# Division of attention contexts: row layout, transfers and stage entry of a macaron block

**Trace summary.** The page is one execution under the profiler, slowest core; times in us unless marked ns, Lnnn a source line. Parts: engine busy times, 40 slices in busy tenths (PEclk is TensorE's granted clock), DMA queues, the critical chain, the costliest instruction groups (busy, mean ns, idle before and its releaser), DMA issues.

```text
span 967.7 us, 25461 instructions
## 1 busy us (share of the span) xinstructions
PE 922.6 (95%) x8566; PEld 655.3 (68%) x8566; DVE 604.5 (62%) x2004; ACT 523.8 (54%) x981; POOL 342.0 (35%) x406
## 2 busy tenths in 40 slices
PE   2999999999978899999999999999999999999998
PEld 1556656566646688888788888878886666666664
DVE  6888888655665466666676666666654454455444
ACT  2566666455445465656556565556554555455453
POOL 7334335999811010111111010111103645654654
PEclk9999999999999999999999999999999999999999
DMA  8000000000014423344443422344400000000000
GB/s 216 19 0 0 0 0 1 0 0 0 0 35 100 99 57 69 83 87 87 87 87 65 85 64 63 70 87 87 89 2 1 22 22 11 22 22 11 22 22 22
DMA packets 41568, 43.85 MB, mean 45 GB/s; under 512 B 6976, under 2 KB 24896, under 8 KB 41536
## 3 DMA queue, kind: packets, MB, share of 16 engines
q1 hardware_dynamic: 39520, 42.95, 19.9%
q10 hardware_dynamic: 2016, 0.47, 0.3%
HBM read 5.58 MB, written 4.19 MB: 10 GB/s over the span
## 4 chain that ended last, share of the span: by engine, by line
PE 87%; DVE 7%; issue 2%; POOL 1%; SPq 1%; ACT 1%; DMA 1%; DVEq 0%; ACTq 0%; POOLq 0%
PE bank L1297 11%; PE bank L1208 11%; PE bank L1088 7%; PE bank L1089 7%; PE bank L1090 7%; PE bank L1121 6%; PE bank L1280 6%; PE bank L1162 5%; PE bank L1330 5%; PE bank L1308 4%; DVE aw L919 3%; PE bank L1083 3%; PE bank L1333 2%; DVE xn L769 2%; PE bank L1262 2%; PE bank L1096 2%
## 5 line engine op out<-in xcount | busy, mean ns | idle before, releaser
L591 POOL TENSOR_TENSOR var_eps<-mean_var,eps_tile 128x4 f32<-128x4 f32 x49 | 10.0, 205 | 496.8 <-DVE mean_var L720 496.8
L919 DVE TENSOR_TENSOR aw<-bank,causal 128x512 f32<-128x512 f32 x256 | 158.6, 682 | 9.0 <-PE bank L1297 8.2
L1297 PE MATMUL bank<-qf,kf 64*128 64x128 f32 x2048 | 132.8, 280 | 0.0
L1297 PEld LDWEIGHTS bank<-qf,kf 64*128 64x128 f32 x2048 | 120.5, 189 | 17.4 <-issue 10.4
L474 ACT COPY aw<-bank 128x512 f32<-128x512 f32 x128 | 68.7, 589 | 104.6 <-PE bank L1308 104.6
L466 ACT ACTIVATE qf<-bank 128x512 f32<-128x512 f32 x128 | 77.6, 606 | 48.4 <-PE bank L1280 48.4
L943 DVE SCALAR_TENSOR_TENSOR qk_low<-bank,bqk_sb,qk_high 128x512 fp32r<-128x512 f32 x32 | 24.0, 750 | 101.8 <-ACT qk_high L482 101.8
L657 POOL TENSOR_TENSOR ez_all<-two,z_all 128x32 f32 x16 | 86.8, 5452 | 1.0 <-DVE z_all L848 1.0
L607 POOL TENSOR_TENSOR ez<-two,z 128x32 f32<-128x32 f32 x16 | 86.9, 5429 | 0.4 <-DVE z L900 0.4
L1280 PE MATMUL bank<-qk_stack,proj_parts 128*128 128x512 f32 x256 | 76.5, 421 | 8.9 <-DVE aw L919 4.5
L1088 PE MATMUL bank<-xnTh,w1h_perturbed 128*128 128x512 f32 x128 | 84.3, 659 | 0.7 <-issue 0.7
(11 more groups left out here) (184 smaller groups left out, 1894.6 us busy)
## 6 DMA issues: line engine op xcount, KB each, us to landing
qk_stack<-qk_high SPq DMA_DIRECT2D x128, 128.0 KB, 2.4
qk_stack<-qk_low SPq DMA_DIRECT2D x128, 128.0 KB, 2.4
out_x<-x_all SPq DMA_DIRECT2D x16, 256.0 KB, 2.3
x_all<-in_L_attn_x SPq DMA_DIRECT2D x7, 512.0 KB, 7.1
w_clean<-in_L_ffn_W SPq DMA_DIRECT2D x2, 256.0 KB, 3.7
x_all<-in_L_attn_x SPq DMA_DIRECT2D x2, 256.0 KB, 6.1
abs_b_row<-in_L_ffn_b ACTq DMA_DIRECT2D x1, 256.0 KB, 4.2
proj_copies<-in_L_attn_proj SPq DMA_DIRECT2D x16, 8.0 KB
```

The costliest lines, as they stand in the source:

```text
L919: V.tensor_tensor(blocks, DIAG_BANK[b][e][:, :].rearrange("p (y k t) -> p y k t", y=2, k=2), causal[:, :].unsqueeze(1).unsqueeze(1).to_bro ...
L1297: last = mm(DIAG_BANK[b][e][:, at:at + P], k[rows, cols], q[rows, cols], start=True, stop=True)
```

**Timings so far.**

| What | us |
|---|---|
| Time, median of 3 runs (lowest, highest) | 970.1 (966.86, 970.34) |
| The profiled execution, its span | 969.58, 967.7 |
| Busy over the span: TensorE, VectorE, ScalarE, GpSimd | 922.6, 604.5, 523.8, 342.0 |
| Busy from 500 to 600 us, all in attention: TensorE, VectorE, ScalarE | 98.51, 63.36, 58.90 |
| Start of the normalised input's transposes in two tiles that follow each other | 502.47, 529.55 |
| VectorE: start and busy time of one step's four masks, start of the next step's | 513.28, 2.48, 520.14 |
| Last product of the perturbed stage, first feature product of attention | 283.75, 289.25 |

**Reference program.**

```python
# attention, 16 heads of D = 8, M = 64 features, chunks of 128 rows
q, k, v = split(layernorm(x) @ Wqkv.T + bqkv)
qp, kp = relu(q @ proj), relu(k @ proj)            # per head
aw = (qp @ kp.T) * tril(ones)                      # within a chunk
ctx = qp @ kv_state + aw @ v                       # kv_state: kp.T @ v of the chunks before
norm = qp @ k_state + aw.sum(-1)
out = ctx / (norm + 1e-6)
x = x + out.reshape(b, t, 128) @ Wout.T + bout

# feed-forward: an expert with clean weights and one with perturbed weights
x = x + 0.5 * (p_clean * ffn(h, W1, b1, W2, b2) + p_perturbed * ffn(h, W1p, b1p, W2p, b2p))
```

**Patch.** Values and ones now stand in alternate columns, so that contexts and sums come out of the product in alternate rows (value d of a head in row 2d, its sum in row 2d + 1, eight times over). ScalarE's copy of the contexts adds 1e-6 to the odd rows. Four transfers in each tile, with steps of two rows, bring the sums of both sets to one tile and the contexts to another, row against row; VectorE takes four reciprocals of 128x128 and multiplies; the quotient stands as the projection wants it, and `Wout`'s rows are placed to match. The three groups of transposes, the two divisions and one copy of before are gone. Both projections of q and k for tile i + 1 now run in steps 0 and 1 of tile i, from their own split tiles `anTh` and `anTl`; the value product and the quotient's projection run in step 2, the normalised input's transposes in step 3. At the entry of attention, the first tile's projections, values and transposes run inside the last two perturbed tiles, whose output banks change for it; the preparation of attention's weights on GpSimd moves into the clean stage, and two normalisations are taken earlier.

```diff
@@ SyncE: transfers
-                    row = (g // 2) * 2 * HG * D + (2 * j + g % 2) * D
-                    sp.dma_start(wout_p[row:row + D, :],
+                    row = j * VW + (g % 2) * 2 * D + g // 2
+                    sp.dma_start(wout_p[row:row + 2 * D - 1:2, :],
...
+            def place(i):
+                sp.wait_ge(ctxT_ready, SETS * (i + 1))
+                for o in range(SETS):
+                    sp.dma_start(den[o:P:2, :], ctxT[o][1:P:2, :]).then_inc(placed, 16)
+                    sp.dma_start(ctxv[o:P:2, :], ctxT[o][0:P:2, :]).then_inc(placed, 16)
...
+            def tile_moves(i, first=False):
+                if not first:
+                    place(i - 1)
                 for g in range(GROUPS):
+                    stack(i + 1, g)
@@ ScalarE
-            def ctx_copy(i, o):
+            def ctx_copy(i, o, first=False):
                 act.wait_ge(aw_used, GROUPS * i + 2 * (o + 1))
-                nc.scalar.copy(ctxT[o][:, :], C_BANK[:, :]).then_inc(ctxT_ready, 1)
-
-            def ctxn_copy(i, src=JOB_BANK):
-                act.wait_ge(ctxnT_psum, i + 1)
-                nc.scalar.copy(ctxnT[:, :], src[:, :]).then_inc(ctxnT_ready, 1)
+                if not first:
+                    act.wait_ge(placed, 16 * PLACES * i)
+                if not first and o == 1:
+                    act.wait_ge(ctxn_ready, i)
+                nc.scalar.activation(ctxT[o][:, :], C_BANK[:, :], ACT.Identity,
+                                     bias=delta_col[:, 0:1]).then_inc(ctxT_ready, 1)
@@ GpSimd, clean stage: the work of attention's weights moves in between its tiles
+            with pool.Fori(0, 3) as i:
+                clean_body(i)
...
+            with pool.Fori(3, 5) as i:
+                clean_body(i)
+            pool.wait_ge(proj_loaded, 16 * N_PROJ)
+            nc.gpsimd.tensor_copy(proj_parts[:, :], proj_copies[:, :]).then_inc(proj_rounded, 1)
...
@@ VectorE
-            def ctx_normalised(i, o, nth, first=False):
-                dve.wait_ge(ctok_psum, SETS * i + nth + 1)
...
+            def ctx_reciprocal(i, parts):
+                dve.wait_ge(placed, 16 * PLACES * (i + 1))
+                for k in parts:
+                    V.reciprocal(rden[:, k * P:(k + 1) * P], den[:, k * P:(k + 1) * P]).then_inc(den_step, 1)
+
+            def ctx_multiplied(i, n, first=False):
+                dve.wait_ge(den_step, n)
+                if not first:
+                    dve.wait_ge(attn_psum, i)
+                V.tensor_tensor(ctxnT[:, :], ctxv[:, :], rden[:, :], ALU.mult).then_inc(ctxn_ready, 1)
...
@@ VectorE, attn_body, as it is after
                 for g in range(GROUPS):
+                    if g < 2 and not last:
+                        qk_low(i + 1, g)
+                    if g == 2:
                         if not last:
                             values(i + 1, 1 - par)
+                        if not (first or second):
+                            attn_finished(i - 2, i - 2)
+                    if g == 3 and not last:
+                        if before_last:
+                            split_xnT(i + NT + 2)
                         else:
+                            split_xnT(i + NT + 2, anTh, anTl)
                     diag_masked(i, g, first)
                     if g == 0 and not last:
                         stats(i + NT + 2, following)
                     if g == 1 and not last:
                         dve.wait_ge(xnT_psum, i + NT + 2)
                         normalise(i + NT + 2, following)
+                    if g == 2 and not first:
+                        ctx_reciprocal(i - 1, (0, 1))
+                    if g == 3 and not first:
+                        ctx_reciprocal(i - 1, (2, 3))
+                        ctx_multiplied(i - 1, SUB * i, second)
@@ TensorE, perturbed_body (the last two tiles)
-                if last:
-                    xn_transposed(NT)
...
                     output(0)
+                    if before_last:
+                        xn_transposed(NT)
+                    if last:
+                        pe.wait_ge(qk_low_ready, 1)
+                        xn_transposed_after_values()
                     hidden(3)
                 output(1)
                 output(2)
-                if last:
+                if before_last:
                     pe.wait_ge(feat_w_ready, 2)
                     pe.wait_ge(xnT_split, NT + 1)
                     qk_projected(0, 0)
                 output(3)
-                if last:
-                    qk_projected(0, 1, DIAG_BANK[0][1])
+                if before_last:
+                    qk_projected(0, 1, CROSS_BANK[0])
@@ TensorE, attn_body
-            def ctx_transposed(i, o):
-                pe.wait_ge(ctxT_ready, SETS * i + o + 1)
                 for r in range(SUB):
-                    last = nc.tensor.transpose(X_BANK[:, r * P:(r + 1) * P], ctxT[o][:, r * P:(r + 1) * P],
-                                               ident[:, :])
-                last.then_inc(ctok_psum, 1)
-            def ctxn_transposed(i, dst=JOB_BANK):
...
-                    if g == 0 and not (first or second):
-                        projected(i - 2)
-                    if g == 1 and not last:
+                    if g == 2 and not last:
                         v_projected(i + 1)
-                    if g == 2 and not last:
+                    if g == 3 and not last:
                         xn_transposed(i + NT + 2, JOB_BANK)
-                    if g == 3 and not first:
-                        ctxn_transposed(i - 1)
...
+                    if g == 0 and not last:
+                        pe.wait_ge(xnT_split, i + NT + 2)
+                        pe.wait_ge(qk_low_ready, 2 * (i + 1))
+                        if not (first or second):
+                            pe.wait_ge(attn_added, i - 1)
+                        qk_projected(i + 1, 0)
+                    if g == 1 and not last:
                         pe.wait_ge(qk_low_ready, 2 * (i + 1) + 1)
                         qk_projected(i + 1, 1)
-                        ctx_transposed(i - 1, 1)
...
+                    if g == 2 and not (first or second):
...
+                        projected(i - 2)
...
                     scores(i, g, not (last and g == 3))
```

More of the change, by code:

```diff
@@ L62, in macaron_kernel @@
     COPIES = P // (HG * D)
+    PLACES = 2 * SETS
     VW = 32
@@ L330, in _, with stack @@
                 for j in range(HG):
-                    row = (g // 2) * 2 * HG * D + (2 * j + g % 2) * D
-                    sp.dma_start(wout_p[row:row + D, :],
+                    row = j * VW + (g % 2) * 2 * D + g // 2
+                    sp.dma_start(wout_p[row:row + 2 * D - 1:2, :],
                                  wout_t[(g * HG + j) * D:(g * HG + j + 1) * D, :]).then_inc(wout_placed, 16)
-            def stack(i, first):
-                sp.wait_ge(qk_low_ready, 2 * (i + 1))
-                for g in range(GROUPS):
[L340 to L349, removed]
+            def stack(i, g, first=False):
+                if g == 0:
+                    sp.wait_ge(qk_low_ready, 2 * (i + 1))
+                if not first:
+                    sp.wait_ge(feat_psum, 2 * PAIRS * (i - 1) + 4 * (g + 1))
+                for c in range(COPIES):
+                    sp.dma_start(qk_stack[c * HG * D:(c + 1) * HG * D, :, g, :].bitcast(F32),
+                                 qk_part[c % 2][g * HG * D:(g + 1) * HG * D, :, :].bitcast(F32)).then_inc(stacked[g], 16)
+            def place(i):
[3 more added lines that the diff above has]
+                    sp.dma_start(ctxv[o:P:2, :], ctxT[o][0:P:2, :]).then_inc(placed, 16)
+            for g in range(GROUPS):
+                stack(0, g, True)
+            def tile_moves(i, first=False):
+                if not first:
+                    place(i - 1)
+                for g in range(GROUPS):
+                    stack(i + 1, g)
+            tile_moves(0, first=True)
+            with sp.Fori(1, NT - 1) as i:
+                tile_moves(i)
+            place(NT - 2)
+            place(NT - 1)
             with sp.Fori(0, NT) as i:
@@ L465, in features @@
                             act.wait_ge(cross_psum, 2 * (GROUPS * i + g - 1))
+                        if first and g == 0 and y == 1 and a == 1:
+                            act.wait_ge(ytok_psum, 2 * NT)
                         nc.scalar.activation(dst[2 * (g % 2) + y][:, :], src[y][:, :], ACT.Relu).then_inc(feat_ready, 1)
@@ L504, in attn_body @@
                         features(i + 1, 0, False)
[L505 to L510, removed]
+                    if g < 2 and not last:
+                        qk_high(i + 1, g)
                     cross_copied(i, g, first)
                     if g == 0 and not first:
-                        ctx_copy(i - 1, 1)
+                        ctx_copy(i - 1, 1, second)
                     if g == 2:
-                        ctx_copy(i, 0)
+                        ctx_copy(i, 0, first)
             act.wait_ge(b_loaded, 16 * N_B)
@@ L537, in _ @@
```

(94 more changed lines are left out.)

236 lines of the change are left out of this document (103 added, 133 removed).

**Predicted.** TensorE, busy 98.51 of 100 us, was taken to set the attention stage's pace. From 970.1 us, gains of about 23, 5 and 8 (36 together) less some 2 us gave likeliest 935 us, range 924 to 951.

**Effect.** The kernel now needs 1.6% less time.

| | before | after |
|---|---|---|
| Median, us (lowest, highest; runs) | 969.44 (966.86, 970.34; 4) | 953.43 (949.54, 955.85; 4) |
| Ratio, 95% interval | | 0.9838 (0.9815 to 0.9862) |
| Profiled execution's span, us | 967.7 | 952.2 |

The change is faster by 16 us (969.44 less 953.43). Forecast were 35 us (970.1 less 935) and 935 us; the measured time lies 2.4 us above the range.

A forecast was written before the change was run, and what follows sets the result against it.

The forecast's parts named there:

- the forecast's terms (36 less 2): Attention stage: about 23 us of transposes, 5 of waits and 8 at the entry gained; some 2 us of cover lost.
- the entry: Entry of attention: stack transfers start during the last perturbed tiles, projections move away from them; 8 us of waits back.
- 1.48 us of transposes: Each attention tile: two context groups at 0.53 us and one quotient group at 0.42 leave TensorE, about 23 us over 16 tiles.
- a wait for the normalised input: Attention tiles: its transposes move one step later, freeing most of 6.7 us waited for VectorE, say 5 us.
- lost cover: In one step of attention, ScalarE's copies lose cover on TensorE, some 2 us in all.
- the condition that VectorE's and ScalarE's answers still come in time: Attention stage: work leaving TensorE's queue counts in full only if these engines' answers stay timely; 36 us gained.
- it fits: Behind a mask: two reciprocals and a 0.7 us product, at most 3.5 us, fit tightly in 4.4 us between mask groups.
- The way to the other side: Late transfers or reciprocals hold up masks; a 3.8 us stall in each of 15 tiles, 991 us; chance of slower 0.04.

**Why the prediction was wrong.**

The change made the kernel 16 us faster, 969.4 to 953.4 us, where 35 us were forecast. What went missing was lost by orders of work that the change itself made, mainly at the exit of the attention stage (9.6 us) and in its tiles (7.5 us from tile 2 to tile 14). By the profiles 15.5 us were gained for the 34 of the forecast's terms (36 less 2). Of the 18.5 us between them, 2.2 more were lost in the clean stage and 0.3 behind the exit; the entry and the last tile gave 1.0 us more than forecast. (The forecast's sum is rounded: 16 times 1.48 us are 23.7, not 23, and with that it comes to its 935 us.)

**The exit was not priced: 9.6 us lost.** The forecast had terms for the tiles and the entry and none for the first tile of the second feed-forward, where the last two attention tiles are finished; it took the saved transposes as gain there too. The stretch from the second feed-forward's first product to its second input transposes grew from 26.2 to 35.7 us. VectorE had been given the second-last tile's sum, the last tile's reciprocals and its product behind the expert probabilities, and there it stood 4.55 us for GpSimd's power of 5.46 us. TensorE waited 3.5 us for the bank, then 1.9 us for the product, and ran at half clock for some 6 us behind the first and some 3 us behind the second. With these three moved ahead of the probabilities the stretch took 25.3 us and the kernel 944.0 us (0.9762 of the time before, 0.9733 to 0.9790).

Part of it is the clock: granted was 0.74 of full speed on the mean from 712 to 732 us, and after the first wait products of 128x512 started 0.43 us apart (719.42 and 719.85 us) where they had started 0.23 apart just before. The Trainium skill, in TensorE: Matmul & The Clock Gate, section "Wait — 56ns, not 53.3ns?", gives 426.7 and 215.7 ns for that spacing at 1.2 and at 2.4 GHz; the trace agrees with both to within 0.02 us, so the low level is 1.2 GHz. A run with the same two waits, in which only GpSimd's preparation stood elsewhere, kept the full clock from 711 to 731 us, and the time between the two input transposes there was 17.5 us for 22.05. So up to 4.5 us of the exit's loss are the clock, and whether an execution pays them differs from one to the next; this is more than the 2.4 us by which the measured time lies above the range.

**A tile saved 1.02 us where 1.63 were forecast: 7.5 us over tiles 2 to 14.** The forecast took 26 us from 16 tiles (1.48 us of transposes and most of a wait for the normalised input, less 2 us of lost cover). That was the right price for the work: with the value product and the quotient's projection moved back to the heads of steps 1 and 2, a tile fell from 27.07 to 25.43 us, by 1.64, and the kernel took 943.6 us. The step that failed is the condition that VectorE's and ScalarE's answers still come in time. The forecast tried it on the reciprocals alone, in the gap behind a mask group ("it fits"), and there it was right: with copies in their place the tile stayed at 26.05 us. But the masks have another chain in front of them. In step 0 of the kernel after it reads, in the timeline:

```profile
499.00 1.20 PE L1330 MATMUL bank<-qk_stack,proj_parts 128*128 128x512 f32 x4
...
501.55 0.71 ACT L512 ACTIVATE qk_high<-bank,bqk_sb 128x512 fp32r<-128x512 f32 x1
...
502.29 0.75 DVE L1010 SCALAR_TENSOR_TENSOR qk_low<-bank,bqk_sb,qk_high 128x512 fp32r<-128x512 f32 x1 [1.62 <-ACT qk_high L512]
...
502.96 2.47 DVE L977 TENSOR_TENSOR aw<-bank,causal 128x512 f32<-128x512 f32 x4
...
504.81 0.40 PE L1383 MATMUL bank<-aw,v_aug 128*32 128x128 f32 x8
...
505.78 1.18 PE L1330 MATMUL bank<-qk_stack,proj_parts 128*128 128x512 f32 x4 [0.57 <-DVE aw L977]
```

ScalarE's high part follows the features, VectorE's correction follows that, and the four masks follow the correction; they end at 505.43 us, and the next features start at 505.78, 0.57 us after TensorE was ready for them. Before, two steps of a tile had such a correction, and a job of 0.9 us stood behind each of them, the quotient's projection and the value product:

```profile
515.29 1.16 PE L1262 MATMUL bank<-wout_p,ctxnT 128*128 128x128 f32 x8
516.20 1.18 PE L1280 MATMUL bank<-qk_stack,proj_parts 128*128 128x512 f32 x4
...
522.33 1.16 PE L1271 MATMUL bank<-wv_t,xnT 128*128 128x128 f32 x8
523.24 1.18 PE L1280 MATMUL bank<-qk_stack,proj_parts 128*128 128x512 f32 x4
```

The masks of these steps ended at 515.76 and 522.62 us, when TensorE was at the job: the chain was hidden. After, the corrections are those of steps 0 and 1; the value product, now at the head of step 2, hides the second, the projection has gone behind the features, and nothing hides the first. So the wait came up: 7.3 us over 13 tiles. Four transposes that nothing reads, put in that place, cost no time at all; in step 3, where TensorE waits for nobody, they cost 0.35 us a tile.

**The transposes were a little oversized.** A group between features and scores was read as 0.53 us, from its start to the next; the same stretch without one is only 0.45 us shorter, which makes 1.32 us a tile rather than 1.48. That the tile with the jobs moved back met the forecast all the same is in part luck: the waits for the normalised input gave back 6.2 us rather than 5 (6.7 before, 0.5 after), and the 2 us for ScalarE's lost cover did not show, for TensorE had no idle time left in that run.

**The clean stage was not looked at: 2.2 us lost.** GpSimd's preparation of attention's weights was moved into it, and while its subtraction of 2.37 us ran, VectorE's normalising operation beside it took 2.40 us instead of 0.34, so that one clean tile took 1.7 us longer. With that work back behind GpSimd's powers of the perturbed stage, the stretch from the second input transposes to the first perturbed product took 141.9 us for 143.9 (141.75 before). The time of that kernel, 950.4 us or 0.9839 of the time before, is too noisy to show the 2 us.

**The entry was right in size.** Forecast were 8 us. The entry and the first two tiles took 11.6 us less, some 2 us of which are what two tiles save anyway. A wait of 4.3 us was left, and half clock behind it: 16 transfers issued 0.64 us apart on one queue end before ScalarE may write the next tile's high part. With four of them on a second queue the wait was 1.7 us, the clock stayed full, and the stretch up to tile 2 took 158.3 us for 162.1.

**The way to the other side did not come.** It was that late reciprocals or transfers would hold up the masks in every tile. The waits for masks did come, but from the correction in front of them, and were 0.6 us each, not 3.8.

With the four orders mended (at the exit, in the tiles, in the clean stage and at the entry) and the same work, the kernel took 931.3 us, 0.9603 of the time before (0.9583 to 0.9623), and is the fastest of all that were run.

**What to carry to other kernels.**

When work leaves a queue, or moves within it, ask what waited behind it unseen: here two jobs of 0.9 us had each stood over a chain of other engines, and the new order left one chain bare, at 0.6 us a tile. Price the first and the last tile of a stage by themselves; there the order of the other engines' queues is another one, and a short sum placed behind a wait for a slow engine held up a bank for 3.5 us, and in most profiles the clock fell behind it. A free slot behind an operation shows that more work fits there, not that the operation itself is in time. And when work is moved into another engine's idle time, look whether the operations beside it still take as long as before: here one of VectorE's took 2.40 us for 0.34.

**What the runs showed of the hardware.**

A reciprocal took 0.18 us for 128x4, 0.35 for 128x32 and 0.90 for 128x128, so it does not scale with the columns from its short form; a copy of 128x128 took 0.22 us.

The same wait of 3.5 us at the exit stands in seven profiles. Over 20 us around it the granted clock was 0.74 in four of them, the changed kernel's among them, 0.92 in two and 1.00 in one, and the time to the next input transposes was 21.8 to 22.05, 19.05 to 19.13 and 17.5 us, with no difference in the work there.

GpSimd's work held up VectorE's normalising operation of 128x128 (0.34 us otherwise) in the clean stage of the kernel after: it took 2.40 us beside a subtraction of 2.37 us, 0.95 beside a cast of 1.04 us and 0.65 beside a subtraction of 0.73 us. Beside the same subtraction of 64x1024, put behind the powers, four of VectorE's additions that read a bank took their usual 0.34 us. Why is not shown by any run here.
